# Two expert loops: input weights copied to fixed buffers as the stationary side, biases added by ScalarE and VectorE

## What was changed

The first product of a tile is formed the other way round: blocks of 128 columns of the expert's input weights become the stationary side and the turned rows the moving one, so that the hidden values come out already turned, and the output product can read them after the activation. For this VectorE copies the expert's input weights (512 columns; in L3 516, four of which hold the first bias) to one of two fixed buffers, at an offset held in its own register. In L3 ScalarE adds the first bias as it applies relu, in four activations of 128 columns, and VectorE adds the second as it takes the output from PSUM. In L2 ScalarE multiplies the rows with the score ahead of the transpose. The three-part splits of the biases, their row moves and their products are gone. The loads of row tiles wait for `e_xT` instead of `e_h`. The second bias is loaded to all partitions in one DMA ahead of the L3 loop.

```diff
-        onesr = sb("onesr", [3, 128], BF16)
...
-        hb, hT, act2 = kbd, Pt, sc2
-        b1r = maskR[0:3, :]
-        b2r = sb("b2r", [3, NE * D], BF16)
-        b2l = sb("b2l", [64, 3, 16])
-        b2b = sb("b2b", [64, 3, 16], BF16)
+        hT, act2 = Pt, sc2
+        IN_COLS = [512, 512 + TPC]
+        w_tile = [KT[:, IN_COLS[1] * i:IN_COLS[1] * i + IN_COLS[1]] for i in range(2)]
+        b2_all = KT[:, 2 * IN_COLS[1]:2 * IN_COLS[1] + NE * D]
...
-                    sp.wait_ge(b_split, 10)
-                    sp.wait_ge(s2_ready, CHUNKS)
-                    for j in range(3):
-                        sp.dma_start(b1r[j:j + 1, :].rearrange("o (b k) -> o b k", b=64), dlb[:, j, :]).then_inc(b_rows, 16)
-                        sp.dma_start(b2r[j:j + 1, :].rearrange("o (b k) -> o b k", b=64), b2b[:, j, :]).then_inc(b_rows, 16)
                     vb_unit = UNIT * G * 2 * (E + 1)
+                    n = IN_COLS[1]
                     for e in range(NE):
-                        sp.wait_ge(pv_ready, units_before[3] + -(-512 * (e + 1) // vb_unit))
-                        sp.dma_start(wv[:, 512 * e:512 * e + 512], a["L3_ffn_W1T"][e]).then_inc(experts_loaded, 16)
+                        sp.wait_ge(pv_ready, units_before[3] + -(-n * (e + 1) // vb_unit))
+                        sp.dma_start(wv[:, n * e:n * e + n], a["L3_ffn_W1b"][e]).then_inc(experts_loaded, 16)
                     for e in range(NE):
-                        sp.wait_ge(pv_ready, units_before[3] + -(-512 * (NE + e + 1) // vb_unit))
-                        sp.dma_start(wv[:, 512 * (NE + e):512 * (NE + e + 1)].rearrange("p (j d) -> p j d", j=4),
+                        at = NE * n + 512 * e
+                        sp.wait_ge(pv_ready, units_before[3] + -(-(at + 512) // vb_unit))
+                        sp.dma_start(wv[:, at:at + 512].rearrange("p (j d) -> p j d", j=4),
                                      a["L3_ffn_W2T"][e].rearrange("(j p) d -> p j d", p=128)).then_inc(experts_loaded, 16)
+                    sp.wait_ge(staged, 2 * units_before[4])
+                    sp.dma_start(b2_all, a["L3_ffn_b2"].broadcast_to([128, NE * D])).then_inc(b2_loaded, 16)
...
                     if j == 0 and g >= 2:
-                        sp.wait_ge(e_h, before + 4 * g - 4)
+                        sp.wait_ge(e_xT, before + 4 * g - 4)
...
+                experts = [v.alloc_register(f"expert_w{m}{i}") for i in range(4)]
+                expert = lambda i: v.snap(experts[i], min_val=0, max_val=NE - 1)
+                cols = IN_COLS[m]
+                if m == 0:
+                    v.wait_ge(sh_up, 2 * CHUNKS)
+                    v.wait_ge(experts_loaded, 16 * 6)
+                else:
+                    v.wait_ge(staged, 2 * units_before[4])
+                    v.wait_ge(experts_loaded, 16 * (6 + 2 * NE))
+                    v.wait_ge(b2_loaded, 16)
+
                 def expert_step(k, turn, u, live):
                     s = u % 2
+                    if live(3):
+                        e_back = expert((u + 1) % 4)
+                    if live(0):
+                        v.reg_load(experts[u % 4], slot_e[0:1, bass.ds(k, 1)])
+                        if m == 0:
+                            wait_reuse(v, e_hidden, before + k - 1)
+                        else:
+                            wait_reuse(v, e_h, before + k - 1)
+                        v.tensor_copy(w_tile[s][:, 0:cols], wv[:, bass.ds(expert(u % 4) * cols, cols)]).then_inc(e_weights, 1)
+                    if m == 1 and live(3):
+                        us = (u + 5) % 8
+                        v.wait_ge(e_out, before + k - 2)
+                        if us % 4 == 0:
+                            wait_reuse(v, rows_out[us // 4], 64 * (tiles // 8) + 64 * (turn - (1 if u < 3 else 0)))
+                        v.tensor_tensor(ys[us // 4][:, 128 * (us % 4):128 * (us % 4) + 128], psO[(s + 1) % 2][:, 0:128],
+                                        b2_all[:, bass.ds(e_back * D, D)], ALU.add).then_inc(e_y, 1)
                     if u % 4 == 3 and live(0):
 
                         v.wait_ge(e_turned, before + k + 1)
                         v.wait_ge(e_turned, before + k + 1)
                         wait_reuse(v, e_hidden, before + k - 1)
                         v.tensor_copy(xT[s], (psT, psY)[s][:, 0:128]).then_inc(e_xT, 1)
-                    if live(1):
+                    if m == 0 and live(1):
                         r = (s + 1) % 2
-                        if m == 0:
-
-                            v.wait_ge(e_act, before + k)
-                            wait_reuse(v, e_hturned, before + k - 2)
-                            score = by_row(xl[(u + 7) % 8 // 4], m)[:, (u + 3) % 4, D + 1:D + 2]
-                            v.scalar_tensor_tensor(hb[r][:, 0:F], psS[r][:, F:2 * F], score, act2[r][:, 0:F],
-                                                   ALU.mult, ALU.mult).then_inc(e_h, 1)
-                    if live(2):
-                        v.wait_ge(e_hturned, before + k - 1)
-                        wait_reuse(v, e_out, before + k - 3)
-                        v.tensor_copy(hT[s][:, 0:F], psP[s][:, 0:F]).then_inc(e_hT, 1)
-
-                pipeline(v, tiles, 8, 2, expert_step)
+                        v.wait_ge(e_act, before + k)
+                        wait_reuse(v, e_out, before + k - 2)
+                        v.tensor_tensor(hT[r][:, 0:F], act2[r][:, 0:F], psS[r][:, F:2 * F], ALU.mult).then_inc(e_h, 1)
+
+                pipeline(v, tiles, 8, 1 if m == 0 else 3, expert_step)
...
-            v.wait_ge(b_loaded, 32)
-            split3(dl, dlb, b_split, 0)
-            split3(b2l, b2b, b_split, 5)
...
-                def expert_step(k, turn, u, live):
+                def swish_step(k, turn, u, live):
                     s = u % 2
-                    if live(1):
-                        r = (s + 1) % 2
-                        act.wait_ge(e_hidden, before + k)
-                        if m == 0:
-                            wait_reuse(act, e_h, before + k - 2)
-                            score = by_row(xl[(u + 7) % 8 // 4], m)[:, (u + 3) % 4, D + 1:D + 2]
-                            act.activation(act2[r][:, 0:F], psS[r][:, 0:F], ACT.Silu, scale=score).then_inc(e_act, 1)
-                        else:
-                            wait_reuse(act, e_hturned, before + k - 2)
-                            act.activation(hb[r][:, 0:F], psS[r][:, 0:F], ACT.Relu).then_inc(e_h, 1)
+                    if live(0):
+                        if u % 4 == 0:
+                            act.wait_ge(tiles_loaded[u // 4], 64 * (turn + 1))
+                        x_tile = by_row(xl[u // 4], 0)[:, u % 4, :]
+                        act.activation(x_tile[:, 0:D], x_tile[:, 0:D], ACT.Copy, scale=x_tile[:, D + 1:D + 2]).then_inc(e_scaled, 1)
+                    if live(2):
+                        act.wait_ge(e_hidden, k - 1)
+                        wait_reuse(act, e_h, k - 3)
+                        act.activation(act2[s][:, 0:F], psS[s][:, 0:F], ACT.Silu).then_inc(e_act, 1)
                     if live(3):
-                        act.wait_ge(e_out, before + k - 2)
+                        act.wait_ge(e_out, k - 2)
                         us = (u + 5) % 8
                         if us % 4 == 0:
 
-                            wait_reuse(act, rows_out[us // 4], 64 * (tiles // 8) * m + 64 * (turn - (1 if u < 3 else 0)))
+                            wait_reuse(act, rows_out[us // 4], 64 * (turn - (1 if u < 3 else 0)))
                         act.activation(ys[us // 4][:, 128 * (us % 4):128 * (us % 4) + 128], psO[(s + 1) % 2][:, 0:128],
                                        ACT.Copy).then_inc(e_y, 1)
 
+                def relu_step(k, turn, u, live):
+                    s = u % 2
+                    act.wait_ge(e_hidden, before + k + 1)
+                    wait_reuse(act, e_out, before + k - 1)
+                    for j in range(F // 128):
+                        cols = slice(128 * j, 128 * j + 128)
+                        done = act.activation(hT[s][:, cols], psS[s][:, cols], ACT.Relu, bias=w_tile[s][:, 512 + j:513 + j])
+                    done.then_inc(e_h, 1)
+
                 if m == 0:
                     act.wait_ge(sh_out, CHUNKS)
-                pipeline(act, tiles, 8, 3, expert_step)
+                    pipeline(act, tiles, 8, 3, swish_step)
+                else:
+                    pipeline(act, tiles, 8, 0, relu_step)
...
-                if m == 1:
-                    pe.wait_ge(b_rows, 96)
-                w_out_at = (NE + 1) * 512 if m == 0 else NE * 512
+                w_out_at = (NE + 1) * 512 if m == 0 else NE * IN_COLS[1]
 
 
                 experts = [pe.alloc_register(f"expert{m}{i}") for i in range(4)]
                 def expert_step(k, turn, u, live):
                     s = u % 2
                     if live(0):
-                        if u % 4 == 0:
+                        if m == 0:
```

(56 more changed lines are left out.)

## What the kernel has to compute

```python
# L2_ffn (I = 256), beside a shared expert
top_id = argmax(x @ gate_w); score = sigmoid(max(x @ gate_w))
xs = x * score
g = einsum('th,ehi->eti', xs, rt_gate)
u = einsum('th,ehi->eti', xs, rt_up)
y = einsum('eti,eih->eth', silu(g) * u, rt_down)      # the row of top_id is kept

# L3_ffn (D_FF = 512)
expert_idx = argmax(xf @ Wr.T + br)
h = relu(einsum('td,efd->etf', xf, W1) + b1[:, None, :])
y = einsum('etf,edf->etd', h, W2) + b2[:, None, :]    # the row of expert_idx is kept
```

## Where the time went without the edit

| | us |
|---|---|
| median of three runs | 1191.35 |
| lowest, highest | 1190.15, 1196.58 |
| profiled execution, its time | 1189.87 |
| its span | 1188.0 |

### Its profile

How to read it: one execution, slowest core, us unless ns; L and a number is a source line. 1 busy time by engine, 2 the same in 40 slices (tenths; PEclk the granted TensorE clock), 3 DMA queues, 4 the chain that set the end, 5 groups by cost and what they waited for, 6 DMA issues and landing times. The chain is left out here.

```text
span 1188.0 us, 32674 instructions
## 1 busy us (share of the span) xinstructions
PE 1009.9 (85%) x12628; PEld 702.2 (59%) x12629; DVE 761.5 (64%) x1607; ACT 573.8 (48%) x1093; POOL 378.0 (32%) x414
## 2 busy tenths in 40 slices
PE   4789998988989989998458899999489989799993
PEld 2467774565667647776347675655257777446662
DVE  5678885468888488886855554554778886323332
ACT  2646665644565546665456531334346666122220
POOL 5043313144331123342000063447133352513331
PEclk8899999899999999999769999999699999789997
DMA  7599920000000000005000011223001111111115
GB/s 225 156 334 315 303 85 1 5 6 2 2 3 2 2 1 2 2 3 179 12 1 1 1 44 48 64 65 105 2 13 35 46 46 46 38 39 47 39 39 154
DMA packets 83888, 74.70 MB, mean 63 GB/s; under 512 B 8304, under 2 KB 78128, under 8 KB 83760
## 3 DMA queue, kind: packets, MB, share of 16 engines
q1 hardware_dynamic: 78480, 63.10, 18.6%
q0 software_dynamic: 4608, 9.50, 2.4%
q10 hardware_dynamic: 672, 0.27, 0.1%
HBM read 26.00 MB, written 46.59 MB: 61 GB/s over the span
## 5 line engine op out<-in xcount | busy, mean ns | idle before, releaser
L1530 ACT ACTIVATE P_t<-ps_pt 128x512 f32<-128x512 f32 x256 | 145.9, 596 | 136.6 <-PE ps_pt L1825 131.3
L1839 PE MATMUL psT<-VB,P_t 128*64 128x18 f32 x4096 | 165.8, 214 | 27.6 <-ACT P_t L1530 20.6
L1839 PEld LDWEIGHTS psT<-VB,P_t 128*64 128x64 f32 x4096 | 140.3, 137 | 66.6 <-ACT P_t L1530 49.2
L925 DVE TENSOR_REDUCE mx<-ps_sc 128x16 f32<-128x1024 f32 x128 | 150.1, 1214 | 16.0 <-PE ps_sc L1813 16.0
L1825 PE MATMUL ps_pt<-cst,work 128*128 128x128 f32 x1024 | 152.0, 282 | 0.0
L936 DVE TENSOR_TENSOR work<-ps_sc,mx 128x1024 f32<-128x1024 f32 x128 | 150.1, 1213 | 0.0
L1493 ACT ACTIVATE work<-work 128x1024 f32<-128x1024 f32 x128 | 128.3, 1049 | 34.6 <-DVE work L936 34.2
L746 POOL DMA_INDIRECT ys_dram<-work,to_row x80 | 76.6, 957 | 150.6 <-ACT work L1705 123.0
L1825 PEld LDWEIGHTS ps_pt<-cst,work 128*128 128x128 f32 x1024 | 113.0, 142 | 5.5 <-ACT work L1493 1.5
L619 POOL TENSOR_TENSOR kbh<-KT,cst 128x512 f32<-128x512 f32 x64 | 65.2, 1039 | 139.9 <-PE ps_sc L1813 106.7
L619 POOL TENSOR_TENSOR rt<-KT,cst 128x512 f32<-128x512 f32 x64 | 65.4, 1043 | 118.3 <-PE ps_sc L1813 118.3
(11 more groups left out here) (337 smaller groups left out, 1771.0 us busy)
## 6 DMA issues: line engine op xcount, KB each, us to landing
xs_dram<-slots SPq DMA_DIRECT2D x1, 17160.0 KB, 57.9
xs_dram<-slots SPq DMA_DIRECT2D x1, 17028.0 KB, 119.5
QT<-ys_dram SPq DMA_DIRECT2D x8, 512.0 KB, 6.0
work<-xs_dram SPq DMA_DIRECT2D x40, 65.0 KB
work<-xs_dram SPq DMA_DIRECT2D x40, 64.5 KB
ctxT<-ctxT_in SPq DMA_DIRECT2D x4, 512.0 KB, 6.4
X<-x_in SPq DMA_DIRECT2D x4, 512.0 KB, 7.9
VB<-L_ffn_W1T_in SPq DMA_DIRECT2D x8, 256.0 KB
```

Of the source, the lines that this page charges most:

```text
L925: v.tensor_reduce(mx4[:, :, HPR * t:HPR * t + HPR], sc[:, :, HPR * t:HPR * t + HPR], AX.X, ALU.max).then_inc(max_ready, 1)
L1530: act.activation(P_t[:, 512 * c:512 * c + 512], ps_pt[:, 512 * (c % 2):512 * (c % 2) + 512], ACT.Copy).then_inc(p_evac, 1)
L1839: mm = pe.matmul(psT[64 * b:64 * b + 64, 144 * t + 18 * g:144 * t + 18 * g + 18], P_t[:, at:at + 64], VB[:, UNIT * u + 2 * t + b, g, :, :] ...
```

## A guess before measuring

The prediction took TensorE to bound the last layer's expert loop: 34 us less over 40 tiles there, plus 4 us in the third layer's loop, 38 us in all, giving 1,154 us, 8 times in 10 between 1,142 and 1,170.

## On the chip

The edit saved 5.1% of the run time.

The changed kernel takes 1132.56 us (median of 8 runs, 1129.01 to 1136.54) where the kernel before takes 1192.48 us (8 runs, 1190.15 to 1198.80). The ratio is 0.949, 95% interval 0.9466 to 0.9515: 5.1% faster, 60 us.

The account below looks back on a forecast made before the run.

Parts of the forecast that it names:

- TensorE sets the time of that loop: Last layer's expert loop: TensorE never idle, so what leaves it leaves the time; 0.85 us a tile, 34 us over 40.
- ScalarE and VectorE can take the work in their idle time: Expert loops: ScalarE's four activations 1.1 us, VectorE's work about 1.3 us a tile, both under 2.2 us.
- the bound of 692 ns: VectorE's copy of 516 weight columns takes at most the 692 ns of the copy it loses.
- The rival case: Both loops: VectorE's copies slow or waiting, 3.2 and 2.1 us a tile, 1,204 us; slower overall given 0.04.
- The term that failed: the bias products: Last layer's loop: first bias product and transposes take 0.81 us together, second bias product about 0.16 us; all leave.
- fixed costs (1.1 us and 1.0 us): Last layer's loop: row turning plus first products stay about 1.1 us a tile, the output product 1.0 us.
- a reserve for gaps: Last layer's loop: a little added for gaps to 1.1 and 1.0 us, making some 2.2 us a tile.
- The second term that failed: the third layer's loop (L2): Third layer's loop, period 1.92 us: TensorE loses two transposes, some 0.2 us; counted 0.1 us a tile, 4 us.
- a chain through VectorE: Third layer's loop: from one tile's product to the next but one's weights, becoming nearly as long as two periods.
- The removed splits and moves of the biases: Removed bias splits and row moves give next to nothing.

## Afterwards

### Why the forecast had the right sign and too small a size

The forecast was 38 us less, 1154 us with a range down to 1142 us; measured are 60 us less, 1132.6 us.

**The main cause of the gain.** In the last layer's expert loop (L3) TensorE works without a pause before the change, and the change takes 1.18 us of its 3.07 us per tile away. The pieces were measured one by one on the kernel before: with both bias products left out the period fell to 2.30 us and the kernel took 1159.5 us instead of 1192.0 us; with the four transposes left out as well it was 1.86 us and 1144.5 us. The changed kernel has 1.89 us, 2.2 to 2.4 us at every eighth tile. So 0.77 us come from the bias products, 0.44 us from the transposes, and 0.03 us are given back because four narrow products take 0.89 us where the wide one takes 0.86 us. That is 47 us over 40 tiles, of which the longer steps at the turns of the loop give 1.8 us back; the loop went from 126.7 to 81.3 us, 45 of the 60 us.

**That TensorE sets the time of that loop** was forecast and is right: after the change too the profile shows it waiting only 0.8 us ahead of its first products in 60 us.

**That ScalarE and VectorE can take the work in their idle time** is right as well. Four activations take 1.14 us together (1.1 us forecast), VectorE's copy of 516 columns 456 ns, below the bound of 692 ns used. The rival case, in which VectorE's copies at a register's offset drive both loops to 3.2 and 2.1 us a tile, didn't come about: they run at 1.89 and 1.65 us.

**The term that failed: the bias products.** They were priced by their own stretches in the timeline, 0.31 us and 0.16 us. They cost 0.77 us, 12 us more over 40 tiles, because the products beside them ran slower too: without them the wide product took 0.86 us instead of 0.96 us, the output product 0.89 us instead of 0.98 us, the transposes 0.44 us instead of 0.50 us, the turning of the rows 0.11 us instead of 0.16 us. The forecast carried these slower neighbours over to the new kernel as fixed costs (1.1 us and 1.0 us) and added a reserve for gaps: 2.2 us a tile, where 1.89 us came.

That three rows are behind it was shown by two kernels. With BF16 bias products of 128 rows instead of 3 the neighbours were as short as without bias products, the loop's period was 2.58 us and the kernel took 1170.5 us, 20 us less for more data per product. With 3 rows of float32 the neighbours were as long as before (0.16, 0.96, 0.49 and 0.99 us); that kernel took 1233.5 us. Both read their bias operands at fixed places, where the kernel before has a register's offset, so the offset does not make the neighbours longer; whether it has a share in the other 0.20 us a tile, by which the two BF16 products themselves are longer than with 128 rows, is open.

The weights of a product of 3 rows are loaded only when that product starts (0.96 us after the start of the one before), those of one of 128 rows while the product before runs (0.44 us after its start). Why three rows do this no run here shows. The Trainium skill, in "TensorE: Matmul & The Clock Gate", Part 2 ("Step-by-step: what each phase is for"), says that TensorE may pull weight loads ahead of running products if the row groups don't conflict or the load goes to the background buffer; the early loads of the 128-row weights agree with that. The same page of the Trainium skill, in Part 3 ("The mechanism"), says that weight loads overlap with running products only when the row groups differ; here 128-row loads overlap with 128-row products, so for this kernel the measurement decides against that sentence.

**The second term that failed: the third layer's loop (L2).** Forecast were 4 us, measured 14.0 us. That TensorE loses some 0.2 us of work a tile is right: 1.63 to 1.45 us where it doesn't wait, 7.2 us in all. The forecast then took half of that off for a chain through VectorE that would be nearly two periods long. Away from the turns of the loop two tiles together took 3.1 to 3.2 us after the change, less than two periods of the 1.92 us that the forecast had; but every second tile is still 0.2 to 0.3 us late, by the profile for want of VectorE's copy of the turned rows. And the forecast never looked at the time that was there beside TensorE's work: 14.9 us in the loop before, 8.1 us after. Of the 14.0 us, 1.6 us lie behind the last turning of rows (6.1 to 4.5 us), where the shorter pipeline has less left to do.

In the loop before, every fourth tile was late. In the middle of the loop's body of eight tiles the cause was found: its row tiles came late, and behind that wait TensorE still had to load the register with the expert's number ahead of its first product, which started 0.78 us behind the turning. With the row tiles loaded earlier alone the loop of before took 2.9 us less, with the register loaded ahead of the wait alone 2.5 us less, for the same steps; each is one profiled execution, and the kernel's time moved by less than 0.5%. In the changed loop this late step is gone, and a step of about 2.05 us is left at each turn of the loop, where neither edit helped and the cause is open. Which part of the change removed how much of the 6.8 us beside TensorE's work was not separated: the earlier loads, the register that TensorE no longer needs for its first product, and the shorter chain from product to product may all act there, and that is argued, not shown. The load of the register itself still stands between the turning and the first product in the changed kernel, and at a turn of the loop that gap is still 0.72 us (767.37 to 768.09). With the first product's weights read at a fixed place alone the kernel's time did not differ beyond the uncertainty, 0.9974 (0.9935 to 1.0012), though the loop of its profiled execution took 78.2 us instead of 80.1 us.

**The removed splits and moves of the biases** were to give next to nothing, and the stretch between the loops is 0.5 us shorter (224.1 to 223.6 us).

### What to carry to other kernels

Where one engine is busy throughout, the cost of a small instruction is not its own stretch in the timeline: compare its neighbours with the same instructions where it is absent (here a wide product of 0.96 us beside one of 0.86 us), and don't carry the slowed neighbours over into the forecast. A bias added as a product of a few rows can cost more than it seems (here 0.77 us a tile where its own stretches are 0.47 us), and a fused bias on an engine with idle time is then worth more than it looks. And in a loop with an uneven step, look for the period of the long steps first; it points to where the cause may lie: in a group of four loads, or at the turn of an eight-tile body.

### What the runs showed of the hardware

- A product of 3 rows between products of 128 rows costs TensorE more than one of 128 rows: two BF16 bias products cost 0.77 us a tile with 3 rows (at a register's offset) and 0.28 us with 128 (at fixed places). 0.29 us of the difference are the neighbours, which are as long with 3 rows of float32 at fixed places; whether the offset has a share in the other 0.20 us is open. In float32 with 3 rows the same two products brought the kernel to 1233.5 us, in part by a lower granted clock in its first tiles, and the load path stood idle 0.76 us at both edges of the wide bias product.
- A float32 product of 512 columns with the weights loaded in time takes 0.86 us at a granted clock of 1.00 (2.4 GHz), four of 128 columns with four sets of weights 0.89 us: weight loads that overlap cost next to nothing here.
- With a load of a register on TensorE behind a wait, the product that follows starts late: 0.78 us between turning and product, 0.30 us with the load ahead of the wait.
